# Attention and routed MLP on one core: other slots for the work between the heads, statistics of the input computed early, and the two halves of three value matmuls side by side

**Trace summary.** How to read it: one execution, slowest core, us unless ns; L and a number is a source line. 1 busy time by engine, 2 the same in 40 slices (tenths; PEclk the granted TensorE clock), 3 DMA queues, 4 the chain that set the end, 5 groups by cost and what they waited for, 6 DMA issues and landing times.

```text
span 962.8 us, 22324 instructions
## 1 busy us (share of the span) xinstructions
PE 882.2 (92%) x7696; PEld 571.1 (59%) x7696; DVE 740.9 (77%) x1786; ACT 579.8 (60%) x1164; POOL 510.1 (53%) x657
## 2 busy tenths in 40 slices
PE   2789999999898999999989988999999999999995
PEld 1334444444443444444434347799999999999985
DVE  2779989899998898989998437777777777777673
ACT  2157877687776777867777643345555454545541
POOL 5132433466665665656653426505555555555497
PEclk9569999899999999999999769899999999999998
DMA  5646354545454545453542002525555554554286
GB/s 124 140 91 146 98 121 106 125 117 137 120 133 118 136 121 133 116 138 101 147 109 63 26 12 75 172 66 166 156 156 169 146 173 147 166 150 143 65 276 218
DMA packets 108692, 123.28 MB, mean 128 GB/s; under 512 B 13798, under 2 KB 81510, under 8 KB 108582
## 3 DMA queue, kind: packets, MB, share of 16 engines
q1 hardware_dynamic: 99494, 102.70, 40.6%
q0 software_dynamic: 9088, 19.15, 6.4%
HBM read 69.91 MB, written 51.00 MB: 126 GB/s over the span
## 4 chain that ended last, share of the span: by engine, by line
PE 70%; DVE 12%; issue 5%; POOL 5%; ACT 4%; DMA 2%; SPq 1%; POOLq 0%; DVEq 0%
PE ps_o L677 13%; PE ps_s L643 11%; PE ps_s L801 10%; DVE neg_max L1050 6%; PE ps_st L817 6%; PE ps_o L817 5%; PE ps_turn L817 5%; PE ps_st L801 3%; PE ps_turn L689 2%; PE ps_shared L632 2%; POOL row_place L598 2%; PE ps_shared L712 2%; DVE qk_place L1045 2%; PE ps_shared L783 2%; PE ps_o L723 2%
## 5 line engine op out<-in xcount | busy, mean ns | idle before, releaser
L1050 DVE TENSOR_REDUCE neg_max<-ps_s 128x2 f32<-128x512 f32 x512 | 342.1, 684 | 62.6 <-PE ps_s L643 57.3
L877 ACT ACTIVATE prob_place<-ps_st 128x512 f32<-128x512 f32 x512 | 293.4, 600 | 68.7 <-PE ps_st L666 64.8
L643 PE MATMUL ps_s<-k_place,place 48*128 48x256 bf16 x1024 | 192.0, 286 | 36.7 <-DVE neg_max L1050 20.4
L589 POOL DMA_INDIRECT pair_rows<-x_place,mark_row x156 | 149.7, 960 | 140.9 <-DVE mark_row L1237 76.9
L666 PE MATMUL ps_st<-place,k_place 51*128 51x256 bf16 x1024 | 190.6, 283 | 2.4 <-ACT prob_place L877 2.4
L677 PE MATMUL ps_o<-prob_place,v_aug 128*32 128x256 f32 x2048 | 174.0, 414 | 0.7 <-ACT prob_place L877 0.7
L945 ACT ACTIVATE k_place<-prob_place 128x512 f32<-128x512 f32 x148 | 93.2, 631 | 124.4 <-DVE prob_place L1220 116.1
L643 PEld LDWEIGHTS ps_s<-k_place,place 48*128 48x128 bf16 x1024 | 63.9, 96 | 154.0 <-DVE neg_max L1050 96.0
L544 POOL DMA_INDIRECT slot_rows<-row_place,choice_row x128 | 126.0, 984 | 38.6 <-issue 31.8
L1220 DVE TENSOR_SCALAR prob_place<-ps_s 128x512 f32<-128x512 f32 x165 | 113.5, 691 | 10.2 <-PE ps_s L801 5.4
L527 POOL TENSOR_TENSOR rstd<-mv,eps_sb 128x2 f32<-128x2 f32 x64 | 12.7, 198 | 199.3 <-DVE mv L1038 196.1
(11 more groups left out here) (163 smaller groups left out, 1451.1 us busy)
## 6 DMA issues: line engine op xcount, KB each, us to landing
k_parts<-qk_place SPq DMA_DIRECT2D x96, 128.0 KB
place<-q_parts SPq DMA_DIRECT2D x64, 192.0 KB, 3.8
k_place<-k_parts SPq DMA_DIRECT2D x64, 192.0 KB, 4.3
place<-slot_rows SPq DMA_DIRECT2D x39, 272.0 KB, 3.3
place<-in_w_fc SPq DMA_DIRECT2D x39, 256.0 KB, 3.1
place<-in_w_proj SPq DMA_DIRECT2D x39, 256.0 KB, 2.7
row_place<-pair_rows SPq DMA_DIRECT2D x32, 256.0 KB, 3.4
q_parts<-qk_place SPq DMA_DIRECT2D x32, 192.0 KB
```

Of the source, the lines that this page charges most:

```text
L589: pool.indirect_dma_start(out=pair_rows, out_offset=bass.IndirectOffsetOnAxis(mark_row[:, j % V, q:q + 1], 0), in_=y[:, j % V, q, :], in_o ...
L643: done = pe.matmul(ps_s[S_BANK[h]][:, q, :], q_stack[part, b % U, h // 2, q * P:(q + 1) * P], k_stack[part, b % U, h // 2, :], start=True, ...
L877: act.activation(probs[:, other(h) % 8, :, :], ps_st[h % 2][:, :, :], ACT.Exp, scale=SCALE).then_inc(exp_done, 1)
L1050: dve.tensor_reduce(neg_max[:, b % 2, :, h], ps_s[S_BANK[h]][:, :, :], AX.X, ALU.max, negate=True).then_inc(max_done, 1)
```

**Old kernel.**

| what | value |
|---|---|
| measured median | 964.03 us |
| profiled execution, its own time and span | 964.48 us, 962.8 us |
| busy: TensorE, VectorE, ScalarE, GpSimd | 882.2, 740.9, 579.8, 510.1 us |
| row maximum (L1050), 512 of them | 342.1 us, 684 ns each |
| exponential (L877), 512 | 293.4 us, 600 ns each |
| value matmuls (L677), 2048 records in 256 blocks | 174.0 us |
| chain that ended last | PE 70%, DVE 12%, issue 5%, POOL 5%, ACT 4%, DMA 2% |

**Computes.**

```python
# x: (32, 256, 128), 16 heads of depth 8, all float32
x = x + attention(layernorm(x), wq, wk, wv, wo, bo)
x = x + ffn(layernorm(x))

def attention(x, wq, wk, wv, wo, bo):
    q, k, v = split_heads(x @ wq), split_heads(x @ wk), split_heads(x @ wv)
    weights = softmax(einsum('bhqd,bhkd->bhqk', q, k) / sqrt(8))
    return concat(einsum('bhqk,bhkd->bhqd', weights, v)) @ wo + bo

def ffn(x):                       # 8192 tokens, 8 experts of width 512, top 2
    probs = softmax(x @ router_w.T)
    out = sum over the two best experts e of weight_e * square(relu(x @ w_fc[e].T)) @ w_proj[e].T
    return out + square(relu(x @ shared_fc.T)) @ shared_proj.T
```

**Patch.** The slots of the work between the heads come from tables (`AT`, `PV_AT`, `ACT_AT`, `DVE_AT`), and this work now stands behind the scores of its head and not ahead of them. The first three groups of four heads have both halves of their value matmuls behind one head (5, 10 and 15); before they stood behind 5 and 6, 9 and 10, 13 and 14. The projections of q and k stand behind two heads instead of one. The input is loaded in groups of batches straight into `x1_all`; its statistics are computed for 18 batches in the steps before step 0 and for two batches in every second step after that. GpSimd normalises the input ahead of the scatter, and the second normalisation comes one step later. TensorE and GpSimd no longer wait at the start for all constants, and the fills and shared weights are loaded after step 0.

```diff
+    X_GROUPS = [(-3, 0, 1), (-3, 1, 2), (-2, 2, 10), (-1, 10, 18), (2, 18, 20), (4, 20, 22),
+                (6, 22, 24), (8, 24, 26), (10, 26, 28), (12, 28, 30), (14, 30, B)]
...
+    AT = {"xnT": 1, "v": 4, "oT": 4, "mT": 5, "q": 7, "k": 8, "xn2T": 9, "concT": 12, "route": 12, "count": 12, "wo": 14}
+    PV_AT = [(5, 5), (10, 10), (15, 15), (1, 2)]
+    ACT_AT = {"qk_hi": 8, "qk_mid": 10, "o": 13, "last_o": 2}
+    DVE_AT = {"split": 0, "reciprocals": 3, "normalise": 4, "qk_left": 9, "residual": 15, "stats": 16, "variance": 17}
...
+            load_group(0)
+            for w, src in ((wq_sb, wq), (wk_sb, wk)):
+                sp.dma_start(w[:, :], src).then_inc(qk_weights_loaded, 16)
+            load_group(1)
...
+            load_group(2)
...
             for t in range(FIRST, DRAIN):
                 step(t)
+                if t == 0:
+                    load_late()
...
             for t in range(FIRST, DRAIN):
+                for n in range(len(X_GROUPS)):
+                    if X_GROUPS[n][1] == t + 3:
+                        rstd_in(n)
+                normalise_in(t + 3)
+                normalise_out(t - 4)
+                qk_lo(t + 2)
                 scatter(t - 10)
-                normalise_in(t + 3)
-                qk_lo(t + 2)
-                normalise_out(t - 3)
+            normalise_out(B - 2)
...
             pe.wait_ge(consts_ready, 4)
-            pe.wait_ge(consts_loaded, 16 * 6)
...
                     for k in range(QB):
-                        if h == 1 + k and on[-3]:
+                        if h == PV_AT[G - 1][k] and on(t - 3):
                             pv(t - 3, G - 1, k)
-                        if h - k in (5, 9, 13) and on[-2]:
-                            pv(t - 2, (h - k) // 4 - 1, k)
...
+                        for n in range(G - 1):
+                            if h == PV_AT[n][k] and on(t - 2):
+                                pv(t - 2, n, k)
+                    if h == AT["xnT"] and on(t + 2):
+                        xnT_use(t)
+                    if h == AT["v"] and on(t + 1):
+                        project_v(t)
+                    if h == AT["oT"] and on(t - 3):
+                        oT(t - 3)
...
                 for h in range(H):
+                    if on(t):
+                        row_max(t, h)
                     for g, n in links_at(t, h):
                         link(g, n)
...
+                    for n in range(len(X_GROUPS)):
+                        if X_GROUPS[n][0] < 0:
+                            group_stats(n, (t - X_GROUPS[n][0]) * H + h - 8)
+                        elif h == 10:
+                            group_stats(n, t - X_GROUPS[n][0])
```

More of the change, by code:

```diff
@@ L45, in build, with x_group @@
     U = 4
-    XR = 8
     RR = 12
     FIRST, DRAIN = -3, B + 2
+    X_GROUPS = [(-3, 0, 1), (-3, 1, 2), (-2, 2, 10), (-1, 10, 18), (2, 18, 20), (4, 20, 22),
+                (6, 22, 24), (8, 24, 26), (10, 26, 28), (12, 28, 30), (14, 30, B)]
+    WIDEST = max(last - first for _, first, last in X_GROUPS)
+    def x_group(b):
+        return [first <= b < last for _, first, last in X_GROUPS].index(True)
     GQ = U * QB
@@ L87, in build, with due, on @@
     S_AGO = [next(n for n in range(1, H) if S_BANK[h - n] == S_BANK[h]) for h in range(H)]
+    AT = {"xnT": 1, "v": 4, "oT": 4, "mT": 5, "q": 7, "k": 8, "xn2T": 9, "concT": 12, "route": 12, "count": 12, "wo": 14}
+    PV_AT = [(5, 5), (10, 10), (15, 15), (1, 2)]
+    ACT_AT = {"qk_hi": 8, "qk_mid": 10, "o": 13, "last_o": 2}
+    DVE_AT = {"split": 0, "reciprocals": 3, "normalise": 4, "qk_left": 9, "residual": 15, "stats": 16, "variance": 17}
+    SHARED_LAG = {"xnT": 2, "v": 1, "mT": -1, "xn2T": -4, "concT": -3, "wo": -3}
+    SHARED_USES = sorted(SHARED_LAG.items(), key=lambda use: AT[use[0]])
+    def due(table, name, t, h):
+        return t - table[name] // H if h == table[name] % H else None
+    def on(b):
+        return b is not None and 0 <= b < B
     def other(h):
@@ L248, in build @@
         ps_xT = ps_shared
+        qk_weights_loaded = sem("qk_weights_loaded")
         consts_loaded = sem("consts_loaded")
@@ L254, in build @@
         rows_filled = sem("rows_filled")
-        x_loaded = [sem(f"x_loaded{n}") for n in range(2)]
+        x_loaded = [sem(f"x_loaded{n}") for n in range(len(X_GROUPS))]
         stats1_done = sem("stats1_done")
         mv1_ready = sem("mv1_ready")
-        rstd1_steps = sem("rstd1_steps")
+        eps1_added = sem("eps1_added")
+        rstd1_ready = sem("rstd1_ready")
+        centred1_ready = sem("centred1_ready")
         xn1_ready = sem("xn1_ready")
@@ L333, in build, with x_batches @@
         x_rows = x.rearrange("b s d -> (b s) d")
-        def x_batch(b):
-            return x_rows[b * S:(b + 1) * S, :].rearrange("(p q) d -> p q d", p=P)
+        def x_batches(first, last):
+            return x_rows[first * S:last * S, :].rearrange("(b p q) d -> p b q d", p=P, q=QB)
         def chunk_rows(t, c):
@@ L376, in _, with load_group @@
         def _(sp):
[L377 to L387, removed]
-                sp.dma_start(w[:, :], src).then_inc(consts_loaded, 16)
[L389 to L397, removed]
+            def load_group(n):
+                _, first, last = X_GROUPS[n]
+                sp.dma_start(x1_all[:, first:last, :, :], x_batches(first, last)).then_inc(x_loaded[n], 16)
+            load_group(0)
+            for w, src in ((wq_sb, wq), (wk_sb, wk)):
+                sp.dma_start(w[:, :], src).then_inc(qk_weights_loaded, 16)
+            load_group(1)
+            sp.dma_start(bo_sb[:, :], bo.rearrange("(a n) -> a n", a=1).broadcast_to([P, D])).then_inc(consts_loaded, 16)
+            for w, src in ((wv_sb, wv), (wo_sb, wo), (router_sb, router_w)):
+                sp.dma_start(w[:, :], src).then_inc(consts_loaded, 16)
+            load_group(2)
             def fill_slots(first):
@@ L401, in fill_slots, with load_late @@
                              no_rows[:, :, :]).then_inc(slots_filled, 16)
-            sp.wait_ge(no_rows_ready, 1)
-            fill_slots(E * ROOM)
+            def load_late():
+                sp.wait_ge(consts_ready, 4)
+                for a in range(2):
+                    sp.dma_start(k_stack[a * HALF + KR:a * HALF + KM, :, :, :].rearrange("p n h t -> p (n h t)"),
+                                 filler[0:96, 0:1, :].broadcast_to([96, PARTS * U * HH * S // P // 96, P])
+                                 ).then_inc(rows_filled, 16)
+                sp.dma_start(fc_sb[:, :], shared_fc).then_inc(shared_loaded, 16)
+                sp.dma_start(proj_sb[:, :, :], shared_proj).then_inc(shared_loaded, 16)
+                sp.wait_ge(no_rows_ready, 1)
+                fill_slots(E * ROOM)
             def step(t):
@@ L415, in step @@
                                          ).then_inc(stacked[b % 2], 16)
-                if t + 4 >= 2:
-                    load_x(t + 4)
+                for n in range(3, len(X_GROUPS)):
+                    if X_GROUPS[n][0] == t + 1:
+                        load_group(n)
                 b = t - 1
@@ L523, in _ @@
             pool.wait_ge(half_ready, 2)
[L524 to L534, removed]
             def scatter(b):
@@ L546, in scatter, with rstd_in @@
                             in_offset=None).then_inc(scattered[b % RR], 16)
+            def rstd_in(n):
+                _, first, last = X_GROUPS[n]
+                wait(pool, mv1_ready, last)
+                pool.tensor_tensor(rstd1[:, first:last, :], mv1[:, first:last, :, 1], eps_sb[:, 0:last - first, :],
+                                   ALU.add).then_inc(eps1_added, 1)
+                wait(pool, eps1_added, n + 1)
+                pool.tensor_tensor(rstd1[:, first:last, :], rstd1[:, first:last, :], minus_half[:, 0:last - first, :],
+                                   ALU.pow).then_inc(rstd1_ready, 1)
             def normalise_in(b):
@@ L550, in normalise_in @@
                     return
-                wait(pool, mv1_ready, b + 1)
+                wait(pool, rstd1_ready, x_group(b) + 1)
                 wait(pool, xn1_ready, b)
+                pool.tensor_tensor(centred1[:, :, :], x1_all[:, b, :, :],
+                                   mv1[:, b, :, 0:1].broadcast_to([P, QB, D]), ALU.subtract).then_inc(centred1_ready, 1)
                 wait(pool, xnT_done, b - 1)
-                normalise(mv1, centred1, rstd1, xn1[:, b % 2, :, :], x_in[:, b % XR, :, :],
-                          rstd1_steps, b).then_inc(xn1_ready, 1)
-                pool.tensor_tensor(x_in[:, b % XR, :, :], x_in[:, b % XR, :, :],
+                wait(pool, centred1_ready, b + 1)
+                pool.tensor_tensor(xn1[:, b % 2, :, :], centred1[:, :, :],
+                                   rstd1[:, b, :].unsqueeze(2).broadcast_to([P, QB, D]), ALU.mult).then_inc(xn1_ready, 1)
+                if b == 0:
+                    pool.wait_ge(consts_loaded, 16 * 4)
+                pool.tensor_tensor(x1_all[:, b, :, :], x1_all[:, b, :, :],
```

(144 more changed lines are left out.)

32 lines of the change are left out of this document (14 added, 18 removed).

**Effect.** The kernel now needs 5.4% less time.

The kernel after takes 911.87 us (median of 4 runs, 909.27 to 912.56), the kernel before 963.39 us on the same chip; the ratio is 0.946, with a 95% interval of 0.9433 to 0.9487. The forecast was 948 us with a range of 931 to 966.

The account below looks back on a forecast made before the run. The prediction took TensorE and VectorE as both nearly full in the attention steps, waiting for each other through three score banks, with a step not much under 14.9 us. Sum: 964 - 13 (idle) - 4 (start) + 1 (end) = 948 us, range 931 to 966.

Parts of the forecast that it names:

- The step that failed: Attention steps: with no matmul removed, TensorE's 14.9 us busy of a 16.0 us step was held to be nearly the floor.
- a block of 1.36 us: Attention steps: a pair of value blocks holds the scores back about 1.36 us, two row maxima, which three banks just cover.
- The term for the idle: Attention steps: the new slots win idle time, some 0.45 us a step over 28 full steps, 13 us.
- The wait for the last copy of the value sums: TensorE ahead of the output transposes: the copy gets two heads instead of one, so its 4.9 us should go.
- The early statistics: VectorE, 0.7 us a batch: for 18 batches this moves before step 0, where VectorE is busy 5.4 of 24 us.
- The start: Start of the kernel: should give 4 us, since only two weights are awaited, despite 2 MB of early input queued ahead.
- The end of the attention stage: End, at a clock of 0.57: may lose 1 to 2 us to the later second normalisation.
- The strongest way to the other side: Pairs starve VectorE, score wait 1.4 to 1.9 us a step, start wins nothing: about 978 us; slower by over 0.5%: 0.17.

**Why the prediction was wrong.**

The direction was right, the size was not: 911.9 us were measured against a forecast of 948 us and a range down to 931 us.

The main cause of the outcome is that the attention steps became shorter on both of their terms at once, TensorE's own busy time and its idle time. A step took 16.04 us before and 14.44 us after, which over the 27 steps from 4 to 30 is 44.5 of the 55.3 us between the profiled spans. A part of this is the clock, as some steps before ran partly at half of it. In 13 steps that ran at the full clock in all traces a step went from 15.38 to 14.00 us: 0.81 us of it is busy time (14.58 to 13.77 us), and 0.58 us idle time (0.81 to 0.23 us).

The two need each other. With the pairs alone in the old kernel these 13 steps took 15.40 us, so nothing was won; with everything except the pairs (the halves kept apart by the second half of the scores of the same head) they took 14.78 us; with both 14.00 us. In the medians the gain was 12.6, 20.4 and 51.5 us, but the first figure goes mostly with the clock: the pairs alone took 951.3 us, and the two runs of the old kernel at a like clock of 0.98 took 952.7 and 953.6 us.

- The step that failed: "no matmul is removed, so a step can't fall much under 14.9 us". The busy time of the old schedule was taken for a floor, and a gain on it was put at nothing. It holds the time that TensorE loses when it goes from one kind of matmul to another and back: two heads with one half of the value matmuls each took 1.79 us, a head with both and a plain head 1.55 us. Three such places would make 0.72 us a step, an estimate from the one that was read. The runs put it at 0.57 us (halves in separate heads of the new kernel, busy time 14.34 us at full clock) to 0.87 us (halves apart in the same head, 14.64 us), against the 0.81 us that the whole change took off. In the new slots the pairs are worth 24 to 27 us of the kernel's time, from runs at a clock of 0.98 to 0.99 with the halves apart in the same head. The 14.9 us also held some time at half the clock.
- The Trainium skill, page TensorEngine Tiling (Array Packing), section Key Properties, says that a change of the tiling mode drains TensorE. The traces are in keeping with it, as scores on 48 of the rows and value matmuls in 32 columns alternate: a head with the same matmuls took 1.57 us with one more change back and forth, and 1.32 us without. What part of these 0.25 us is the drain itself no run here shows; the two kinds differ in their data type too (bf16 and float32).
- The pairs were counted as a cost only: a block of 1.36 us, worked out from the mean of all value matmuls, which was to hold the scores back for two row maxima. The pair takes 1.00 us (115.93 to 116.93) and two single blocks 0.57 us each. VectorE's wait for scores did not grow, it fell from 34.4 us to 10.3 us for the same 399 maxima.
- The term for the idle had the right mechanism and was too small: 0.45 us a step were expected, 0.69 us came (0.58 us at full clock). The wait for the last copy of the value sums, 4.9 us in 400, did go, as forecast. Most of the rest hangs on where the work on q and k stands, which the forecast didn't single out: with that work back at the end of the step, and the GpSimd order that goes with it, the idle at full clock was 0.78 us again, the waits for maxima went from 7.7 to 15.2 us in 360 us, and the kernel took 935.2 us.
- The early statistics were named as a relief for VectorE. They are none that counts: with loading and statistics back in the steps the kernel took 906.0 us, 6 us less than the one with them early. (After the first 18 batches the new kernel loads two batches every second step, but computes the statistics of one batch in each of the steps 2 to 15.) TensorE bounds the steps, and the 0.7 us of VectorE a batch lie beside its work. Why the early form is slower was not followed up.
- The start was to give 4 us. The first row maximum came 2.3 us earlier, and the next four steps gave 1.2 us of it back. Even this goes with the clock, which from 24 to 72 us was 0.56 before and 1.00 after: with the old start at full clock (the pairs alone) step 4 began after 83.7 us, in the new kernel after 84.5 us.
- The end of the attention stage was to lose 1 to 2 us to the later second normalisation. From step 31 on it won 12.2 us. Much of it goes with the clock: this stretch took 48.2 us at a mean clock of 0.76 before, 44.6 us at 0.85 with the pairs alone, 42.4 us at 0.88 with the halves apart in the same head, 42.1 us at 0.93 with them in separate heads, and 36.0 us at 1.00 in the new kernel. How much of it the pairs give there these runs don't part from the clock. What decides the clock is not shown: the rows only say that TensorE was busy 23.4 of 25.4 us before the clock fell in the old kernel, and 24.2 of 26.1 us where it did not fall in the new one. What follows the stage took 2.5 us more.

The strongest way to the other side, pairs that starve VectorE, was not what happened in the new slots. In the old slots the pairs cost something else: TensorE's wait for exponentials went from 3.4 to 16.6 us in 360 us, because a half of the value matmuls that had filled the time until an exponential was ready now stood behind a later head. In the place that was read, the scores started 0.99 us after the last ones with the half in between and without it.

**What to carry to other kernels.**

The busy time of an engine under one order of its instructions is not a floor under another order. Where matmuls of different kinds alternate, read from the order in time what a block costs by itself and next to its like, and price the changes between them before the waits. Look also at what a block does where it stands: taken out of a wait that it filled, it saves nothing there. So where a step is near full on two engines, test the shorter work and the new places together: at full clock the pairs alone won nothing, the change without the pairs 0.60 us a step, and both 1.38 us. And compare steps at the same granted clock before a difference between two runs is put down to a change.

**What was not expected of the hardware.**

A block of eight value matmuls costs TensorE 0.57 us between other work, and 0.43 us more when it follows its like (1.00 us for sixteen); leaving and re-entering the scores adds to this, so that a head came to 1.57 against 1.32 us. The granted clock in the last 22 us of the attention stage was 0.50 before and 1.00 in the last 26 us after, with TensorE's busy share at 94% (20.84 of 22.2 us) and 93% (24.17 of 26.1 us). The same kernel took from 952.7 us at a mean granted clock of 0.984 to 966.0 us at 0.945.
